# Reordering the first layer's projections and softplus, norm steps across sequences, and a 128-row last block in the down product

## The edit

Three places are changed.

1. First layer. TensorE now does `project(2)` and `project(3)` ahead of `logits_in(0)`, `project(4)` and `project(5)` ahead of `parts_turned` and `logits_in(1)`, `project(6)` ahead of the padding, and `project(7)` right behind `logits_scan(0)`. The padding there has 18 products instead of 24, a later one 16 instead of 10. ScalarE does `rows_in(2)` ahead of unit 6's columns, and `soft_log(0)` and `a_bar(0)` earlier. VectorE has five small operations on `ka` moved behind `convolve(4)`, and the gate logits of seven steps are scaled ahead of the wait for the last step's norm.
2. Norm ahead of the convolution: loading, variance and application go by steps (tile j of all sequences) in place of four neighbouring tiles, and `enter(0)` waits for seven steps, `direct` for all eight.
3. Down product: the last block of h and of `wdnT` is filled with zeros to 128 rows, so transposes, copies and products use 128 everywhere; ScalarE's second copy of a tile is one instruction instead of two.

```diff
--- before.py
+++ after.py
...
@@ -243,7 +242,8 @@
         silu = carve(W1, at, FI)
-        hq = [carve(W1, at, FI) for _ in range(2)]
+        hq_wide = [carve(W1, at, FT * P) for _ in range(2)]
+        hq = [v[:, 0:FI] for v in hq_wide]
         hqT = carve(W1, at, FT, P)
@@ -450,7 +450,7 @@
             for g in range(NT // 4):
-                sp.dma_start(X[:, 4 * g:4 * g + 4, :], x2_tiles[:, 4 * g:4 * g + 4, :]).then_inc(s(f"x_in{g}"), 16)
+                sp.dma_start(X4[:, :, g, :], x2_steps[:, :, g, :]).then_inc(s(f"x_in{g}"), 16)
             for n in range(1, BATCHES):
@@ -565,9 +565,15 @@
                 hand_over(t, t % 2, 16 * (t // 2 + 1))
+            nc.gpsimd.memset(wdnT[FLAST:P, FT - 1, :], 0.0).then_inc(s("pool_step"), 1)
+            pool.wait_ge(s("pool_step"), 4)
+            pool.wait_ge(s("wqT_ready"), 3 * KT)
+            for k in range(2):
+                nc.gpsimd.memset(hq_wide[k][:, FI:FT * P], 0.0).then_inc(s("pool_step"), 1)
+                pool.wait_ge(s("pool_step"), 5 + k)
             pool.wait_ge(s(f"gathered{SLOT_TILES % XRING}"), 16 * (ROUNDS + 1))
             for g in range(NT // 4):
-                roots(g, "ln2_var", "ln2_root", lambda v: v[:, 4 * g:4 * g + 4])
+                roots(g, "ln2_var", "ln2_root", lambda v: step_rows(v, g))
@@ -711,24 +717,24 @@
             act.wait_ge(s("rows_bias"), 1)
             rows_in(0)
             rows_in(1)
+            rows_in(2)
             x_cols_in(6)
             first_taps(6)
-            rows_in(2)
             rows_in(3)
+            soft_log(0)
             x_cols_in(7)
             first_taps(7)
-            soft_log(0)
+            a_bar(0)
+            rows_in(4)
             act.wait_ge(s("gate_parts"), 1)
             nc.scalar.copy(b1T[:, :], bank(0)[:, 0:E * HT])
             nc.scalar.copy(woT.rearrange("p k n -> p (k n)"), bank(0)[:, E * HT:E * HT + 4 * NS]).then_inc(s("woT_ready"), 1)
-            rows_in(4)
-            a_bar(0)
+            rows_in(5)
             act.wait_ge(s("woG_done"), 1)
             for b in range(B):
                 own = slice(32 * b, 32 * b + 2 * NS)
                 last = nc.scalar.copy(woG[own, own], bank(0)[own, P:P + 2 * NS])
             last.then_inc(s("woG_ready"), 1)
-            rows_in(5)
             rows_in(6)
             rows_in(7, (0,))
             soft_log(1)
@@ -845,7 +851,7 @@
             for g in range(NT // 4):
-                ln_apply(g, "ln2_root", "x2_ready", range(4 * g, 4 * g + LN2_ACT[g]))
+                ln_apply(g, "ln2_root", "x2_ready", range(g, g + TB * LN2_ACT[g], TB))
@@ -872,16 +878,14 @@
                 act.wait_ge(s("hq_transposed"), 2 * i + 2)
-                nc.scalar.copy(hqT[:, 4, :], bank(7)[:, 0:P])
-                nc.scalar.copy(hqT[0:FLAST, FT - 1, :], bank(7)[0:FLAST, P:2 * P]).then_inc(s("hqT_ready"), 1)
+                nc.scalar.copy(hqT[:, 4:FT, :].rearrange("p k n -> p (k n)"), bank(7)[:, 0:2 * P]).then_inc(s("hqT_ready"), 1)
                 act.wait_ge(s("hq_transposed"), 2 * i + 2)
-                nc.scalar.copy(hqT[:, 3:5, :].rearrange("p k n -> p (k n)"), bank(7)[:, 0:2 * P])
-                nc.scalar.copy(hqT[0:FLAST, FT - 1, :], bank(7)[0:FLAST, 2 * P:3 * P]).then_inc(s("hqT_ready"), 1)
+                nc.scalar.copy(hqT[:, 3:FT, :].rearrange("p k n -> p (k n)"), bank(7)[:, 0:3 * P]).then_inc(s("hqT_ready"), 1)
@@ -1026,15 +1030,15 @@
             project(1)
             tap_product(2, True)
             x_turned(6)
+            project(2)
             tap_product(3, True)
+            project(3)
             logits_in(0)
-            project(2)
-            project(3)
             x_turned(7)
+            project(4)
+            project(5)
             parts_turned()
-            project(4)
             logits_in(1)
-            project(5)
             parts_product()
             def out_rows(j):
@@ -1052,15 +1056,15 @@
                 nc.tensor.matmul(bank(6 + h), woG, scanC[:, 512 * h:512 * h + 512], start=False, stop=True,
                                  skip_group_check=True).then_inc(s("logits_y"), 1)
-            stay_busy(24, bank(1))
+            project(6)
+            stay_busy(18, bank(1))
             pe.wait_ge(s("woG_ready"), 1)
             pe.wait_ge(s("rows_in"), 3 * 6)
             pe.wait_ge(s("scanC_ready"), 1)
             out_rows(0)
             logits_scan(0)
-            project(6)
+            project(7)
             out_rows(1)
-            project(7)
             pe.wait_ge(s("rows_in"), 3 * 7)
             out_rows(2)
             pe.wait_ge(s("y1_read"), 2)
@@ -1068,7 +1072,7 @@
             pe.wait_ge(s("y1_read"), 3)
-            stay_busy(10, out_bank(4))
+            stay_busy(16, out_bank(4))
             pe.wait_ge(s("scanC_ready"), 2)
@@ -1250,9 +1254,11 @@
             stay_busy(22, bank(7))
-            pe.wait_ge(s("x2_ready"), NT // 4)
-            pe.wait_ge(s("x2_ready_too"), 5)
+            pe.wait_ge(s("x2_ready"), CARRY)
+            pe.wait_ge(s("x2_ready_too"), sum(n < B for n in LN2_ACT[:CARRY]))
             enter(0)
+            pe.wait_ge(s("x2_ready"), TB)
+            pe.wait_ge(s("x2_ready_too"), sum(n < B for n in LN2_ACT))
             for b in range(BATCHES):
@@ -1301,9 +1307,8 @@
                         pe.wait_ge(s("qxT_ready"), min(i + 3, NT) if isinstance(i, int) else i + 3)
-                    w = P if r < FT - 1 else FLAST
-                    last = nc.tensor.transpose(psum[3].rearrange("p a n -> p (a n)")[0:w, P * r:P * r + P],
-                                               hq[k][:, P * r:P * r + w], ident[:, :])
+                    last = nc.tensor.transpose(psum[3].rearrange("p a n -> p (a n)")[:, P * r:P * r + P],
+                                               hq_wide[k][:, P * r:P * r + P], ident[:, :])
                     if r in (3, FT - 1):
...
@@ -1327,8 +1331,7 @@
                         pe.wait_ge(s("hqT_ready"), 2 * i + 2)
-                    w = P if r < FT - 1 else FLAST
-                    last = nc.tensor.matmul(bank(4 + k)[:, 0:D], hqT[0:w, r, :], wdnT[0:w, r, :],
+                    last = nc.tensor.matmul(bank(4 + k)[:, 0:D], hqT[:, r, :], wdnT[:, r, :],
                                             start=(r == 0), stop=(r == FT - 1))
@@ -1346,6 +1349,7 @@
             pe.wait_ge(s("wqT_ready"), n)
+            pe.wait_ge(s("pool_step"), 6)
             pe.wait_ge(s("conv_read"), 4 * BATCHES + 1)
@@ -1416,15 +1420,9 @@
-            link(V.reciprocal(ksum[:, 1:2], ksum[:, 0:1]))
-            V.tensor_scalar(kanorm, kar, ksum[:, 1:2], None, ALU.mult)
-            link(V.tensor_copy(a_1, kar))
-
             convolve(1)
             link(V.tensor_scalar(kmask.bitcast(I32), bank(7)[:, P:P + 1], 1.0 / NK, 1e-4, ALU.mult, ALU.is_gt))
-            link(V.copy_predicated(a_1, kmask.bitcast(I32).broadcast_to([P, KD]), kanorm))
-            link(V.tensor_copy(vw[0:NK, 0, 1:], kac[0:NK, 0, :]))
             dve.wait_ge(s("w96_clear"), 3)
@@ -1467,14 +1465,19 @@
             convolve(2)
+            convolve(3)
+            convolve(4)
             dve.wait_ge(s("a_exp"), 1)
             link(V.reciprocal(a_inv, a_safe))
-            convolve(3)
-            convolve(4)
+            link(V.reciprocal(ksum[:, 1:2], ksum[:, 0:1]))
+            V.tensor_scalar(kanorm, kar, ksum[:, 1:2], None, ALU.mult)
+            link(V.tensor_copy(a_1, kar))
+            link(V.copy_predicated(a_1, kmask.bitcast(I32).broadcast_to([P, KD]), kanorm))
+            V.tensor_copy(vw[0:NK, 0, 1:], kac[0:NK, 0, :])
             soft_arg(0)
@@ -1523,14 +1526,16 @@
             raw = psum[3][:, :, :].rearrange("p a n -> p (a n)").rearrange("p (j b n) -> p b j n", j=TB, b=B)[:, :, :, 0:E]
-            dve.wait_ge(s("ln1_var_pow"), 2 * (TB - 1) + 1)
+            dve.wait_ge(s("ln1_var_pow"), 2 * (TB - 2) + 1)
             dve.wait_ge(s("late_in"), 16 * (5 + 2 * B))
             for b in range(B):
-                last = V.tensor_tensor(bje(r_p)[:, b], raw[:, b], rstd[:, b * TB:(b + 1) * TB].unsqueeze(2).broadcast_to([P, TB, E]), ALU.mult)
-            link(last)
+                V.tensor_tensor(bje(r_p)[:, b, 0:TB - 1], raw[:, b, 0:TB - 1],
+                                rstd[:, b * TB:(b + 1) * TB - 1].unsqueeze(2).broadcast_to([P, TB - 1, E]), ALU.mult)
+            dve.wait_ge(s("ln1_var_pow"), 2 * (TB - 1) + 1)
+            link(V.tensor_tensor(bje(r_p)[:, :, TB - 1], raw[:, :, TB - 1], step_rows(rstd, TB - 1).unsqueeze(2).broadcast_to([P, B, E]), ALU.mult))
             link(V.tensor_tensor(te(r_p), te(r_p), be(gbr), ALU.add))
@@ -1671,11 +1676,11 @@
                 dve.wait_ge(s(f"x_in{g}"), 32)
-                ln_var(range(4 * g, 4 * g + 4), lambda v: v[:, 4 * g:4 * g + 4], "ln2_var")
+                ln_var(range(g, NT, TB), lambda v: step_rows(v, g), "ln2_var")
                 dve.wait_ge(s("ln2_root"), g + 1)
-                for i in range(4 * g + LN2_ACT[g], 4 * g + 4):
+                for i in range(g + TB * LN2_ACT[g], NT, TB):
```

(6 more changed lines are left out.)

## The computation

```python
x = layernorm(x + L0_attn(x))   # selective scan: depthwise conv of 4 taps, product with Win,
                                # delta = softplus(.), A_bar = exp(delta * A), scan along the 1024 rows, product with Wout
x = layernorm(x + L0_ffn(x))    # 8 experts (256 -> 1024 -> 256, relu), the 2 best of a softmax gate per row
x = layernorm(x + L1_attn(x))   # long convolution: 64 companion matrices of 64x64 give one filter of 1024 taps each
x = layernorm(x + L1_ffn(x))    # all weights and activations rounded to FP4 in blocks of 16:
def L1_ffn(x):                  # w_gate, w_up: 704 x 256, w_down: 256 x 704
    gate, y = fp4_linear(x, w_gate), fp4_linear(x, w_up)
    return fp4_linear(silu(gate) * y, w_down)
```

## Baseline

| what | before |
|---|---|
| median of 3 runs | 1022.5 us (1021.54 to 1022.87) |
| profiled execution, its own time | 1021.34 us |
| span of the profile | 1019.5 us |
| mean granted clock of TensorE | 0.985 of full speed |
| busy: PE, PEld, DVE, ACT, POOL | 95%, 79%, 61%, 42%, 46% of the span |
| chain that ended last: PE, DVE, ACT, DMA | 86%, 6%, 3%, 2% |
| of it the experts' two products, L1125 and L1135 | 25% and 24% |
| of it gate and up product L1293, down product L1331, transposes of h L1305 | 14%, 8%, 2% |

### Its profile

How to read it: one execution, slowest core, us unless ns; L and a number is a source line. 1 busy time by engine, 2 the same in 40 slices (tenths; PEclk the granted TensorE clock), 3 DMA queues, 4 the chain that set the end, 5 groups by cost and what they waited for, 6 DMA issues and landing times.

```text
span 1019.5 us, 22176 instructions
## 1 busy us (share of the span) xinstructions
PE 966.2 (95%) x6246; PEld 809.8 (79%) x6247; DVE 622.5 (61%) x1811; ACT 426.9 (42%) x1144; POOL 471.1 (46%) x625
## 2 busy tenths in 40 slices
PE   7888899999999999999999999579999999999996
PEld 4446889999999999999999999379776666666664
DVE  6778734555555555554024545331798899999985
ACT  7754643434343434343444444353223333333332
POOL 1032044434343344434344443330278888888873
PEclk9999999999999999999999999889999999999999
DMA  5059856587878898986977754640000000000000
GB/s 176 13 187 360 249 163 207 159 240 193 221 235 263 212 276 240 307 246 195 268 238 206 221 174 137 165 100 3 1 1 17 15 15 15 15 15 15 15 15 26
DMA packets 126029, 148.38 MB, mean 146 GB/s; under 512 B 52560, under 2 KB 104604, under 8 KB 125344
## 3 DMA queue, kind: packets, MB, share of 16 engines
q1 hardware_dynamic: 111288, 128.67, 40.6%
q0 software_dynamic: 13680, 19.05, 9.4%
q10 hardware_dynamic: 1016, 0.14, 0.1%
HBM read 120.19 MB, written 31.84 MB: 149 GB/s over the span
## 4 chain that ended last, share of the span: by engine, by line
PE 86%; DVE 6%; ACT 3%; DMA 2%; issue 1%; POOL 1%; ACTq 0%; POOLq 0%; DVEq 0%; SPq 0%
PE bank L1125 25%; PE bank L1135 24%; PE bank L1293 14%; PE bank L1331 8%; PE bank L1305 2%; PE bank L1155 1%; PE bank L1235 1%; PE bank L1224 1%; PE bank L1013 1%; PE bank L937 1%; PE bank L1243 1%; PE bank L1000 1%; DMA x_rows<-X,scatter_ids 1%; PE bank L1214 1%; PE bank L1280 1%
## 5 line engine op out<-in xcount | busy, mean ns | idle before, releaser
L1125 PEld LDWEIGHTS bank<-X,W 128*128 128x128 f32 x2272 | 264.6, 192 | 5.6 <-issue 1.3
L1125 PE MATMUL bank<-X,W 128*128 128x128 f32 x2272 | 265.4, 275 | 1.2 <-ACT X L808 1.2
L1135 PE MATMUL bank<-W,X 128*128 x1136 | 257.0, 379 | 0.7 <-DVE X L1627 0.7
L1135 PEld LDWEIGHTS bank<-W,X 128*128 128x128 f32 x1136 | 210.3, 190 | 26.8 <-issue 1.1
L539 POOL DMA_INDIRECT x_rows<-X,scatter_ids x71 | 114.3, 1610 | 248.8 <-DMA x_rows<-X,scatter_ids 101.4
L800 ACT ACTIVATE X<-bank,b1T 128x128 f32<-128x128 f32 x568 | 161.8, 368 | 92.2 <-PE bank L1125 91.6
L1627 DVE TENSOR_TENSOR X<-bank,X 128x256 f32<-128x256 f32 x71 | 30.1, 424 | 257.3 <-PE bank L1135 254.5
L1293 PE MATMUL bank<-W 128*128 128x352 f32 x512 | 157.0, 460 | 0.9 <-ACT W L861 0.9
L1616 DVE SCALAR_TENSOR_TENSOR W<-kac,W 128x64 f32<-128x64 f32 x511 | 146.1, 286 | 16.5
L1293 PEld LDWEIGHTS bank<-W 128*128 128x128 f32 x512 | 94.8, 190 | 48.8 <-ACT W L861 1.4
L813 ACT ACTIVATE X<-X 128x256 f32<-128x256 f32 x71 | 36.1, 509 | 205.2 <-DVE X L1627 205.2
(11 more groups left out here) (254 smaller groups left out, 1145.1 us busy)
## 6 DMA issues: line engine op xcount, KB each, us to landing
W<-in_L_ffn_w SPq DMA_DIRECT2D x79, 1024.0 KB, 12.0
x_rows<-X SPq DMA_DIRECT2D x16, 512.0 KB, 8.5
X<-in_L_attn_x SPq DMA_DIRECT2D x8, 512.0 KB, 8.9
t_rows<-k_rows SPq DMA_DIRECT2D x4, 1024.0 KB, 9.0
R<-t_rows SPq DMA_DIRECT2D x4, 1024.0 KB
X<-x_rows SPq DMA_DIRECT2D x8, 512.0 KB, 7.4
out<-X SPq DMA_DIRECT2D x32, 128.0 KB, 1.7
v_rows<-W SPq DMA_DIRECT2D x3, 1024.0 KB, 10.7
```

The costliest lines, as they stand in the source:

```text
L1125: last = nc.tensor.matmul(bank(2 + 2 * k + hb)[:, P * q:P * q + P], w1_cur[k][:, kt, (4 * hb + q) * P:(4 * hb + q + 1) * P], xgT[k][:, kt, ...
L1135: last = nc.tensor.matmul(bank(6)[:, 0:D], hT[k][:, q, :], W2[:, bass.ds(e * (HT * D) + q * D, D)], start=(q == 0), stop=(q == HT - 1))
```

## Expected

TensorE, without idle time, was taken to set the last part's period. Whole blocks 9.5, first layer 4.5 and gate scaling 0.3 make 14.3 us off 1022.5, so 1008.2; the forecast was 1008.5 us, range 1002 to 1016.

## Timing with the edit

New time over old: 0.9903, so faster.

The changed kernel takes 1013.3 us (median of 5 runs, 1011.1 to 1014.6) against 1022.5 us before: ratio 0.9903, 95% interval 0.9889 to 0.9918. The profiled execution is the slowest of the five (1014.64 us); its span is 1012.8 us, against 1019.5 before.

A forecast was written before the change was run, and what follows sets the result against it.

The forecast's parts named there:

- both terms: Two independent gains: 9.5 us from whole blocks in the last part, 4.5 us from the first layer's new order.
- this term: First layer: less padding and one out_rows moved behind project(7) give 3.5 us, with an earlier first softplus 4.5 us.
- the step that failed: Last part: TensorE's own time sets the period, so whole blocks save 0.30 us a tile, 9.5 us over 32 tiles.
- a limit near this one: Last part: VectorE, idle only 0.62 us a tile, and h's rounding, arriving just in time, hinder more than 0.30 us.
- Its rival: Gap is the wait for GpSimd's rounding, VectorE and GpSimd hold the period, first layer worsens: 1025 us; slower, chance 0.02.
- The split gate scaling: Scaling the gate logits of seven steps ahead of the wait for the last step's norm gives 0.3 us.

## Looking back

### Why the time fell into the forecast range although both terms were off

**The main cause of the gain is the new order in the first layer.** Alone it took 1014.4 us against 1021.7 on the same chip, 7.3 us less, of about 9 for the whole change; the rest of about 2 us isn't clear of noise and has no run of its own. The prediction gave it 4.5 us. Two things make it up, in the traces.

First, the moved work. With six padding products fewer, `project(6)` ahead of the padding and `project(7)` ahead of the second `out_rows`, the second half's softplus starts at 56.92 instead of 61.99 us, and its scan releases the fifth `out_rows` at 69.92 instead of 74.39. That is 4.5 us, the figure that was forecast, but in a handicapped execution: over its first 20 us the granted clock was 0.86, and the four matmuls of its first `project` took 3.62 us. In the trace with the new order alone the clock was 1.00 there, the same matmuls took 2.06 us, and the fifth `out_rows` started at 68.32, 6.1 us earlier than before. So this term was forecast too small. Part of it may be clock as well: from 20 to 47 us the granted clock was 0.94 before and 1.00 in that trace.

Second, and not forecast, the granted clock at the fifth `out_rows`. The timelines of TensorE there, before:

```profile
74.39 1.66 PE L1047 MATMUL bank<-V_first,R 64*128 64x512 f32 x4 [3.23 <-DVE R L1467]
75.98 2.07 PE L1048 MATMUL bank<-X,ident 128*128 128x512 f32 x2
77.85 1.24 PE L1052 MATMUL bank<-R 128*128 128x512 f32 x2
79.02 1.13 PE L1047 MATMUL bank<-V_first,R 64*128 64x512 f32 x4
```

and after:

```profile
69.92 1.13 PE L1051 MATMUL bank<-V_first,R 64*128 64x512 f32 x4 [1.59 <-DVE R L1465]
70.97 1.12 PE L1052 MATMUL bank<-X,ident 128*128 128x512 f32 x2
71.94 1.02 PE L1056 MATMUL bank<-R 128*128 128x512 f32 x2
72.89 1.13 PE L1051 MATMUL bank<-V_first,R 64*128 64x512 f32 x4
```

Before, TensorE had waited 3.23 us for the scan, and over the next 4 us the granted clock was 0.61, so partly at 1.2 GHz; these products took 79.02 - 74.39 = 4.63 us. After, with 16 padding products instead of 10 in front and a wait of 1.59 us, the clock was 1.00 (2.4 GHz) and they took 2.97 us: 1.66 us less. With the new order alone and the padding put back to 10 the clock fell to 0.57 and they took 4.67 us again, so that piece of the trace is due to the padding; that run's total, 1014.7 us, was too close to 1014.4 to show it in the time.

**The whole blocks in the down product: forecast 9.5 us, measured nothing that is clear of noise.** This is the step that failed. Alone they took 1021.4 us against 1021.7 (ratio 0.9991, 0.9978 to 1.0005); in the traces the last part became 2.3 to 2.4 us shorter. The prediction said that TensorE alone set the period of a tile, and that without the change from 128 to 64 rows and back it would save 0.30 us in each of 32 tiles. The price of the row change was nearly right: the tiles that nothing else holds take 8.20 us instead of 8.55, and the down product with its transposes runs without the gaps. The Trainium skill, page "TensorEngine Tiling (Array Packing)", section "Key Properties", says that changing the tiling mode drains TensorE; the trace is in line with that, with 0.348 us for a matmul of 64 rows between blocks of 128 and 0.232 for the others. What failed is that TensorE would go on setting the period. From the fourth tile on it is 8.51 us, 0.04 less than before.

What took its place is GpSimd. In a settled tile of the changed kernel it starts rounding h at 855.19 us and the next h at 863.70, and in between it waits for no other engine: its own instructions for a tile fill the 8.51 us. TensorE's weight loads for the transposes wait 0.5 us a tile for it. Before the change GpSimd waited 0.9 us a tile for VectorE, so its list took about 8.55 - 0.89 = 7.66 us. It is 0.85 us longer after the change, though it has the same instructions, and 0.65 of that is one of them: the power of one column takes 1.20 us instead of 0.55.

That comes from a collision with VectorE. TensorE's shorter tile brings VectorE's scaling of h (704 columns, two tensors read) on to GpSimd's multiplication of x by its scales. Before, in a tile of the settled state, GpSimd had finished at 866.82 and VectorE began at 866.85 us, 0.03 us later; after, in the settled tiles read, GpSimd begins 0.04 to 0.06 us ahead of VectorE, and VectorE's instruction takes 1.33 us instead of 0.87. GpSimd's power, the next on its list, begins inside that instruction (859.70 in 859.16 to 860.49) and ends 0.41 us behind it. The Trainium skill says, on the page "SBUF — State Buffer", section "SBUF: two separate sides", that a port pair which the two engines share is an exclusive lock when VectorE reads two inputs from SBUF and GpSimd reads there too, and that whichever starts first keeps it for its whole instruction. The trace agrees in kind: VectorE's delay is 0.46 us, of the 0.58 that GpSimd's multiplication still had to run. It doesn't agree everywhere, and there the measurement decides: with the multiplication put into a form that reads one tensor and already running (868.65 to 869.51 us), VectorE's scaling began at 869.18 and still took 0.87 us.

How much the collision costs isn't settled, because a second limit stands close behind: a ring of hand-overs through three engines, two tiles long. Ahead of the first tile in which VectorE was held its product of gate and up at 753.79 us led to GpSimd's rounding of h at 761.41, that to TensorE's transposes at 764.72, and these to VectorE's product at 770.55: 16.76 us, or 8.38 a tile. The next such round, from 762.11 to 779.06, took 16.95 us, 8.48 a tile. So, as an estimate from these rows, 0.18 to 0.28 of the 0.35 us that TensorE could save (8.55 to 8.20) would be lost to the ring, and the collision takes the other 0.03 to 0.13, up to 8.51. With GpSimd's multiplication left out, VectorE's scaling took 0.88 us and 28 tiles of the changed kernel 4.3 us less, 8.33 us each on average; the whole time, 1008.1 us, varied too much to show it. The kernel before, with the same left out, kept its 8.55 us a tile and its time (1021.8 against 1021.7), so GpSimd's side binds only behind the change. But that cut shortens GpSimd's list as well. When the multiplication was kept in the form that reads one tensor, VectorE was no longer held, but that form was longer, GpSimd again went from tile to tile without waiting for another engine, and the tiles took 8.72 us.

The prediction had named a limit near this one ("VectorE, which idles only 0.62 us a tile", "the rounding of h, which would then arrive just in time") and had not put it into the sum; that GpSimd itself had only 0.9 us to spare in 8.55 it didn't say. Its rival said that the gap ahead of the transposes was a wait for GpSimd's rounding; that was wrong as a reading of the kernel before (the gaps of the first tiles closed), and right in what it said of the period.

**The end.** Behind the last full tile the profiled execution lost 1.8 us. Its last down product took 4.40 us in the chain, against 2.91 before; from 1001 to 1006 us the granted clock was 0.68, against 1.00 before. With the whole blocks alone the clock stayed at 1.00 there and the product took 2.83 us, behind a wait of TensorE as long as in the changed kernel (2.06 us, against 2.07). So the whole blocks don't explain the fall of the clock; why it fell in this execution stays open.

**The norm by steps** was forecast at nothing, and the traces agree: from the first rows' load to `enter(0)` it took 675.06 - 651.60 = 23.46 us before and 668.92 - 645.53 = 23.39 after. It wasn't run alone.

**The split gate scaling** was forecast at 0.3 us: from the last power of the norm to the operation after the scaling it took 90.75 - 89.02 = 1.73 us before and 84.19 - 82.89 = 1.30 after.

So the gain was 9.2 us instead of 14.3. That the range (1002 to 1016) held the time, 1013.3, is in part luck: the first layer gave about 3 us more than its term, which made up for part of the 9 us that the last part gave less.

### What to carry to other kernels

When an engine at 100% gets faster, the period becomes that of the next limit: the list of another engine, or a ring of hand-overs. Write down, from the timeline, how long each engine waits for others in one tile, and how long one round through all engines takes, divided by the tiles that it spans. Here GpSimd had 0.9 us to spare in a tile of 8.55, and a ring of 8.38 to 8.48 us stood behind it. A gap of 0.03 us between a GpSimd and a VectorE instruction that both read two tensors is a warning, since a small shift of phase can turn it into a collision; here it then stayed in every tile, and it lengthened the list of the engine with little to spare. In a stretch with waits, look at the granted clock behind each wait: six padding products more were worth 1.7 us of TensorE's time in the traces. And look at it at the start of each execution that you compare, as 0.86 instead of 1.00 over the first 20 us cost one of them 1.6 us.

### What the runs showed of the hardware that was not expected

- The engine that comes second pays. With GpSimd ahead by 0.04 us VectorE's 704-column scaling took 1.33 us instead of 0.87; with VectorE ahead by 0.24 us, in the first tile of the changed kernel (740.37 and 740.61 us), its scaling took 0.91 us and GpSimd's multiplication 1.15 instead of 0.62. With VectorE ahead by 0.08 us GpSimd's one-tensor multiplication took 1.50 instead of 0.86.
- A tiny instruction pays as much: GpSimd's power of one column, begun inside VectorE's scaling, took 1.20 us instead of 0.55.
- With that one-tensor form of GpSimd's multiplication already running (868.65 to 869.51 us), VectorE's scaling, begun at 869.18, still took 0.87 us; the two-tensor form, when it was first, held it back to 1.30 to 1.35 us in every tile read. GpSimd's ends are rough in the records, so this is a hint only.
- Blocks of 64 rows between blocks of 128 cost more than full ones: 0.35 us a tile in all, seen in the tiles that nothing else held (8.55 to 8.20 us).
- After a wait of 3.23 us of TensorE (2.93 in another run) the granted clock over the next 4 us was 0.61 (0.57); after one of 1.59 us it was 1.00.
